# A three-stage block: the retention stage without loops, with pairs of abs tiles added on Pool before the den groups

### What does this kernel compute?

```python
qk  = jnp.einsum('bhqd,bhkd->bhqk', qr, kr) * mask[None]        # mask = decay^distance / sqrt(row sum)
den = jnp.clip(jnp.abs(qk).sum(-1, keepdims=True), 1.0, 50000.0)
qk  = qk / den
out = jnp.einsum('bhqk,bhkd->bhqd', qk, vr).transpose(0, 2, 1, 3)
mu, var = out.mean(-1, keepdims=True), out.var(-1, keepdims=True)
out = (out - mu) / jnp.sqrt(var + LN_EPS) * ln_g + ln_b
out = gelu(out.reshape(B, L, H * HD)) @ Wo.T
x   = x + out
```

### What was edited?

- A den group now covers either one key tile or two. For key tiles 2 and 3, and 6 and 7, of each phase Pool adds the two abs tiles (two additions of 128x1024 per pair), and one den group covers the sum. Tiles 6 and 7 of the last phase stay apart. Six den groups are left in a phase (seven in the last), at steps 2, 3, 5 and 7 and at steps 0 and 1 of the next phase.
- The abs buffers grow from 2 to 4 steps.
- The row scale is no longer multiplied into q. It goes into the bounds of the clip of den, a table; the clip is now two small DVE operations, and ACT copies q out of PSUM instead of DVE.
- The side tasks stand at other steps, and in all engines in another order: q at 0, num transpose 1, k 2, den transpose 3, out projection 4 and 5, v 6, z transpose 7; gelu one phase later.
- All hardware loops of the three stages are written out (a `for` in place of `Fori`), and the scratch memory of dynamic DMA is set to 1024 bytes.

```diff
-        absp = [sb(f"absp{n}", [128, 2, QC]) for n in range(4)]
+        absp = [[sb(f"absp{s}_{j}", [128, 2, QC]) for j in range(2)] for s in range(ABS)]
...
+    ABS = 4
+    def pairs(P):
+        return (2, 6) if P < PHASES - 1 else (2,)
+    def den_at(P):
+        if P < PHASES - 1:
+            return {2: (0,), 3: (1,), 5: (2, 3), 7: (4,), 8: (5,), 9: (6, 7)}
+        return {2: (0,), 3: (1,), 5: (2, 3), 6: (4,), 7: (5,), 8: (6,), 9: (7,)}
...
 # TensorE
-            def sums(b, i, first):
...
-                pe.wait_ge(abs_ready, 2 * STEPS * b + 2 * i + 2)
+            def sums(steps):
...
+                if len(steps) == 2:
+                    pe.wait_ge(pair_added, 2 * pair_of[steps[0]] + 2)
+                else:
+                    pe.wait_ge(abs_ready, 2 * steps[0] + 2)
                 for h in range(4):
...
+                    mm = nc.tensor.matmul(den[32 * h:32 * h + 32, :], ones[:], absp[steps[0] % ABS][h // 2][:, h % 2, :],
+                                          start=first, stop=(n + 1 == units_done(P)))
                 mm.then_inc(den_done, 1)
...
+            for S in range(KT * PHASES):
+                for part in range(2):
+                    if S + 1 < KT * PHASES:
+                        scores(S + 1, part)
+                    side_tasks(S // KT, S % KT, part)
+                if S in units_at:
+                    sums(units_at[S])
+                weighted(S)
+            for S in range(KT * PHASES, KT * PHASES + 2):
+                sums(units_at[S])
...
 # DVE
-                nc.vector.tensor_tensor(t1[:].rearrange("p (a b) -> p a b", b=32), pA[:].rearrange("p (a b) -> p a b", b=32),
-                                        rsc[:, g, CROWS * c:CROWS * c + CROWS].unsqueeze(2).to_broadcast([128, CROWS, 32]),
-                                        ALU.mult).then_inc(t1_ready, 1)
-                nc.vector.tensor_scalar(dent[:], nT_A[:, :, 0], 1.0, 50000.0, ALU.max, ALU.min).then_inc(den_ready, 1)
+                nc.vector.tensor_tensor(dent[:], nT_A[:, :, 0], bounds[:, 0, P % 4, :], ALU.max).then_inc(den_floor, 1)
+                dve.wait_ge(den_floor, P + 1)
+                nc.vector.tensor_tensor(dent[:], dent[:], bounds[:, 1, P % 4, :], ALU.min).then_inc(den_ready, 1)
...
 # ACT
+            def absolute(S, j):
+                act.wait_ge(prod_ready, 2 * S + j + 1)
+                before = S - ABS
+                if before >= 0:
+                    if before in pair_of and before - 1 in pair_of and pair_of[before] == pair_of[before - 1]:
+                        act.wait_ge(pair_added, 2 * pair_of[before] + j + 1)
+                    else:
+                        act.wait_ge(den_done, unit_of[before] + 1)
+                nc.scalar.activation(absp[S % ABS][j][:], prod[2 * (S % 2) + j][:], ACT.Abs).then_inc(abs_ready, 1)
...
 # Pool
+            def add_pair(S, j):
+                pool.wait_ge(abs_ready, 2 * (S + 1) + j + 1)
+                nc.gpsimd.tensor_tensor(absp[S % ABS][j][:], absp[S % ABS][j][:], absp[(S + 1) % ABS][j][:],
+                                        ALU.add).then_inc(pair_added, 1)
...
+            for P in range(PHASES):
+                if P > 0 and 6 in pairs(P - 1):
+                    add_pair(KT * (P - 1) + 6, 0)
+                    add_pair(KT * (P - 1) + 6, 1)
+                if has_q(P):
+                    rotate_cos(prep_q(P), (P + 1) % 2)
+                    rotated(prep_q(P))
+                    low(prep_q(P), *stacks_before_q(P))
+                if has_kv(P):
+                    rotate_cos(prep_k(P), P % 2)
+                add_pair(KT * P + 2, 0)
+                if has_kv(P):
+                    rotated(prep_k(P))
+                add_pair(KT * P + 2, 1)
+                if P > 0:
+                    scale_heads(P - 1)
+                if has_gn(P):
+                    group_rstd(P // 4 + 1)
+                if has_kv(P):
+                    low(prep_k(P), *stacks_before_k(P))
+            scale_heads(PHASES - 1)
...
 # in every engine of attention and experts
-            with pe.Fori(1, B - 1) as b:
+            for b in range(1, B - 1):
                 body(b, False, False)
```

More of the change, by code:

```diff
@@ L48, in layer0 @@
[L48 to L61, removed]
@@ new lines, in layer0, with units_done @@
+    units = sorted((KT * P + at, tuple(KT * P + s for s in steps)) for P in range(PHASES) for at, steps in den_at(P).items())
+    units_at = {at: steps for at, steps in units}
+    unit_of = {s: n for n, (_, steps) in enumerate(units) for s in steps}
+    pair_steps = [KT * P + s for P in range(PHASES) for s in pairs(P)]
+    pair_of = {s + d: n for n, s in enumerate(pair_steps) for d in range(2)}
+    def units_done(P):
+        return max(unit_of[KT * P + s] for s in range(KT)) + 1 if P >= 0 else 0
@@ new lines, in has_q, with has_kv, has_gn, outs @@
+    def has_q(P):
+        return P + 1 < PHASES
+    def has_kv(P):
+        return P // 2 + 1 < 2 * B
+    def has_gn(P):
+        return P % 4 == 1 and P // 4 + 1 < B
+    def outs(P):
+        b = P // 4 - 1
+        if b < 0:
+            return []
+        return {0: [(b, 0, 0)], 1: [(b, 0, 1)], 2: [(b, 1, 0), (b, 1, 1)], 3: []}[P % 4]
+    a_tasks = ["gn1", "gn2", "k", "v", "q", "v'", "k'"]
+    b_tasks = []
+    for P in range(PHASES):
+        a_tasks += [("q", P)] if has_q(P) else []
+        a_tasks += [("k", P)] if has_kv(P) else []
+        a_tasks += [("dT", P - 1)] if P else []
+        a_tasks += [("gn1", P), ("gn2", P)] if has_gn(P) else []
+        a_tasks += [("v", P)] if has_kv(P) else []
+        b_tasks += [("nT", P - 1)] if P else []
+        b_tasks += [("o", *o) for o in outs(P)]
+        b_tasks += [("zT", P - 1)] if P else []
@@ L69, in layer0, with prep_q, prep_k @@
+    a_tasks += [("dT", PHASES - 1)]
+    b_tasks += [("nT", PHASES - 1), ("o", B - 1, 0, 0), ("o", B - 1, 0, 1), ("zT", PHASES - 1), ("o", B - 1, 1, 0),
+                ("o", B - 1, 1, 1)]
+    a_order = {t: n for n, t in enumerate(a_tasks)}
+    b_order = {t: n for n, t in enumerate(b_tasks)}
+    o_order = {t[1:]: n for n, t in enumerate(t for t in b_tasks if t[0] == "o")}
+    def prep_q(P):
+        return 3 + 2 * P
+    def prep_k(P):
+        return 4 + 2 * P
     with ExitStack() as ctx:
@@ L180, in body, with load_x, store_x @@
-            def body(b, first, last):
-                if not last:
+            def load_x(b, c, half):
+                if b or c:
+                    sp.wait_ge(xo_out[half], 16 * (2 * b + c))
+                t0 = QC * c + 256 * half
+                sp.dma_start(xo[half][:], x[b, t0:t0 + 256, :].rearrange("(t p) e -> p t e", p=128)).then_inc(xo_in[half], 16)
+            def store_x(b, c, half):
+                sp.wait_ge(o_added, o_order[b, c, half] + 1)
+                t0 = QC * c + 256 * half
+                sp.dma_start(x1[b, t0:t0 + 256, :].rearrange("(t p) e -> p t e", p=128), xo[half][:]).then_inc(xo_out[half], 16)
@@ L183, in body @@
+            for P in range(PHASES):
+                b, p = P // 4, P % 4
+                if p == 0 and b + 1 < B:
                     sp.wait_ge(xn_ready, 2 * b + 2)
                     sp.dma_start(raw[:], xT[b + 1].rearrange("(k p) t -> p k t", p=128)).then_inc(x_in, 16)
[L185 to L188, removed]
@@ L199, in body @@
[L199 to L206, removed]
@@ L208, in _ @@
[L208 to L218, removed]
+                if has_q(P):
+                    stack(prep_q(P), qst[(P + 1) % 2][:, :, :], QUADS["q"], q_stacked)
@@ new lines, in _ @@
+                if p == 1 and b > 0:
+                    load_x(b - 1, 1, 0)
+                if p == 2 and b > 0:
+                    load_x(b - 1, 1, 1)
+                if p == 3:
+                    load_x(b, 0, 0)
+                    load_x(b, 0, 1)
+                if has_kv(P):
+                    stack(prep_k(P), kst[(P // 2 + 1) % 2][:, :, QC * (P % 2):QC * (P % 2) + QC], QUADS["k"], k_stacked[P % 2])
+                for o in outs(P):
+                    store_x(*o)
+            for half in range(2):
+                store_x(B - 1, 0, half)
+                load_x(B - 1, 1, half)
@@ L220, in _ @@
+            for half in range(2):
+                store_x(B - 1, 1, half)
+            for half in range(2):
+                sp.wait_ge(xo_out[half], 32 * B)
         @block.tensor
@@ L223, in _, with a_free @@
             pe.wait_ge(made, NMADE)
[L225 to L230, removed]
+            def a_free(task):
+                before = a_tasks[a_order[task] - 1]
+                if before == "k'":
                     pe.wait_ge(t1_ready, 3)
[L232 to L235, removed]
+                elif before[0] == "q":
+                    pe.wait_ge(t1_ready, prep_q(before[1]) + 1)
+                elif before[0] == "k":
+                    pe.wait_ge(t1_ready, prep_k(before[1]) + 1)
@@ L236, in a_free @@
                 elif before[0] == "v":
[L237 to L241, removed]
-                else:
[L243 to L249, removed]
```

(226 more changed lines are left out.)

441 lines of the change are left out of this document (129 added, 312 removed).

### What does the profiler show before the change?

How to read it: one execution, slowest core, us unless ns; L and a number is a source line. 1 busy time by engine, 2 the same in 40 slices (tenths; PEclk the granted TensorE clock), 3 DMA queues, 4 the chain that set the end, 5 groups by cost and what they waited for, 6 DMA issues and landing times. The chain is left out here.

```text
span 2622.4 us, 43895 instructions
## 1 busy us (share of the span) xinstructions
PE 2512.7 (96%) x15328; PEld 1786.7 (68%) x15328; DVE 1834.2 (70%) x2847; ACT 1449.9 (55%) x2044; POOL 517.6 (20%) x444
## 2 busy tenths in 40 slices
PE   5999999999999999979999969999999999999999
PEld 2444444444444444369999958888888888888888
DVE  4878777777777777657777757666666666666665
ACT  2666565566566566636566545555555555555554
POOL 2333333333333333201212110000000000000000
PEclk8999999999999999989999979999999999999999
DMA  6232222222232222123223143000000000000000
GB/s 233 51 85 60 77 62 79 65 72 75 56 85 59 83 59 70 49 71 111 82 77 115 49 146 106 18 24 24 18 23 24 24 24 24 24 24 24 24 17 16
DMA packets 116786, 157.95 MB, mean 60 GB/s; under 512 B 16272, under 2 KB 82328, under 8 KB 116384
## 3 DMA queue, kind: packets, MB, share of 16 engines
q1 hardware_dynamic: 116640, 156.01, 20.1%
HBM read 72.03 MB, written 33.59 MB: 40 GB/s over the span
## 5 line engine op out<-in xcount | busy, mean ns | idle before, releaser
L488 DVE TENSOR_TENSOR l_prod<-l_scores,l_window 128x1024 f32<-128x1024 f32 x512 | 615.6, 1218 | 220.7 <-PE l_scores L325 186.0
L679 ACT ACTIVATE l_absp<-l_prod 128x1024 f32<-128x1024 f32 x512 | 521.9, 1053 | 282.8 <-PE l_den L350 233.6
L1696 ACT ACTIVATE e_r<-e_h,e_bn,e_rs 128x512 f32<-128x512 f32 x512 | 399.4, 781 | 485.7 <-PE e_h L1547 484.5
L325 PE MATMUL l_scores<-l_qst,l_kst 96*128 96x512 f32 x1024 | 369.3, 457 | 27.9 <-DMA l_qst<-l_lo 12.0
L325 PEld LDWEIGHTS l_scores<-l_qst,l_kst 96*128 96x128 f32 x1024 | 167.4, 190 | 288.3 <-issue 147.9
L1547 PE MATMUL e_y<-e_whi,e_h2lo 128*128 128x256 f32 x1024 | 289.8, 283 | 0.0
L1546 PE MATMUL e_y<-e_wlo,e_h2hi 128*128 128x256 f32 x1024 | 289.7, 283 | 0.0
L1545 PE MATMUL e_y<-e_whi,e_h2hi 128*128 128x256 f32 x1024 | 289.2, 282 | 0.1
L350 PE MATMUL l_den<-l_absp,l_ones 128*32 128x512 f32 x2048 | 274.7, 609 | 0.0
L339 PE MATMUL l_num<-l_prod,l_v 128*32 128x512 f32 x2048 | 269.3, 598 | 0.0
L1791 DVE CAST e_h1hi<-e_r 128x512 fp32r<-128x512 f32 x256 | 111.2, 434 | 224.3 <-ACT e_r L1696 220.2
(11 more groups left out here) (191 smaller groups left out, 4472.2 us busy)
## 6 DMA issues: line engine op xcount, KB each, us to landing
l_kst<-l_hi SPq DMA_DIRECT2D x256, 64.0 KB, 2.0
l_qst<-l_hi SPq DMA_DIRECT2D x256, 64.0 KB, 2.0
l_raw<-in_xT SPq DMA_DIRECT2D x8, 1024.0 KB, 5.6
l_kst<-l_lo SPq DMA_DIRECT2D x128, 64.0 KB, 2.0
l_qst<-l_lo SPq DMA_DIRECT2D x128, 64.0 KB, 2.0
l_xo<-in_x SPq DMA_DIRECT2D x32, 256.0 KB, 2.8
x_scratch<-l_xo SPq DMA_DIRECT2D x32, 256.0 KB, 2.3
l_xr<-x_scratch SPq DMA_DIRECT2D x8, 1024.0 KB, 8.0
```

Source lines behind the costliest of these rows:

```text
L325: mm = nc.tensor.matmul(sc[j][:, s, :], kst[g][0:96, h, 128 * kt:128 * kt + 128], qst[c][0:96, h, :], start=True, stop=True)
L488: nc.vector.tensor_tensor(prod[n % 4][:], sc[j][:], win[:, 4 * g + 2 * j:4 * g + 2 * j + 2, w0:w0 + QC], ALU.mult).then_inc(prod_ready, 1)
L679: nc.scalar.activation(absp[n % 4][:], prod[n % 4][:], ACT.Abs).then_inc(abs_ready, 1)
L1696: nc.scalar.activation(r[m][:], p[m][:], ACT.Relu, bias=bn_[layer][1][:, m, e:e + 1], scale=rs[layer][:, m, e:e + 1]).then_inc(done, 1)
```

### How fast was the old version?

| | |
|---|---|
| median of 3 runs | 2624.17 us (2622.93 to 2625.43) |
| the profiled execution | 2624.51 us, its span 2622.4 us |
| PE / DVE / ACT / POOL busy | 2512.7 / 1834.2 / 1449.9 / 517.6 us |
| granted TensorE clock, mean | 0.984 |
| instructions | 43895 |

### What did the forecast say?

TensorE was taken to set the pace in the retention stage. Savings of 55 us (den groups) and 10 (loops), less 5 (DVE), made 60 us, near 2564 us, with a range from 2544 to 2592.

### Faster or slower?

About level: a run takes 0.37% less time than it did.

| | before | after |
|---|---|---|
| median | 2622.93 us (2619.16 to 2625.43) | 2612.11 us (2610.17 to 2619.32) |
| profiled execution, its span | 2624.51, 2622.4 us | 2612.95, 2611.2 us |
| granted TensorE clock, mean | 0.984 | 0.977 |

The ratio is 0.9963, with a 95% interval of 0.9946 to 0.998: a small gain, under half a per cent but clear of the noise, of about 11 us where 60 were forecast.

A forecast was written before the change was run, and what follows sets the result against it.

The forecast's parts named there:

- 63 den groups off TensorE: Retention stage: two den groups fewer in 31 phases, one in the last, at 0.88 us each on TensorE, saving 55 us.
- the loops: Retention batch loop: unrolling removes most of TensorE's 11.6 us of issue waits ahead of scores, saving 10 us.
- a loss of 5 for DVE: Phases without an out projection, key tile 4: DVE's two products of 1.218 us set the step's length, costing 5 us.
- nothing for Pool's additions: Retention phases: 126 additions bring Pool near 23 us of 32 per full phase, not the bound, so no cost.
- its fixed order: Pool's order delays the pair sum or scaled heads: 3.5 us per phase, adding 112 us, about 2671 us; slower 0.06.
- The rival: Follow-up theory: new side-task order overloads DVE between products; 2600 to 2612 us even without additions; no chance given.
- The narrower theory: Follow-up theory: DVE's second clip delays key tile 5's products; leaving it out gives 2570 to 2592 us; no chance given.
- The layout: New layout and order of side tasks in the retention stage: the forecast sum had no term for it, 0 us.

### Why was the prediction wrong?

The forecast was 2564 us (2544 to 2592); the kernel takes 2612.1. The sum had a gain of 55 us for 63 den groups off TensorE, a gain of 10 for the loops, a loss of 5 for DVE, and nothing for Pool's additions because Pool had room. The last term and the first were too good by 50 and 24 us; loops and layout gave 23 us more than forecast and hid part of that. So the direction was right only through loops and layout: the den groups for pairs with their additions on Pool, the idea of the change, made the kernel 24 us slower (2588.0 to 2612.1 us). The single steps add up, from the kernel before at 2621.4 us (measured beside these runs; 2622.9 beside the result):

| step | measured | forecast |
|---|---|---|
| loops of all stages written out | -22.5 (2599.0) | -10 |
| new layout and order of tasks, eight den groups two steps behind | -10.9 (2588.0) | 0 |
| two den groups fewer per phase, no additions | -25.8 (2562.2) | -50 (55 less 5) |
| Pool's 126 additions, and TensorE's wait for them | +49.9 (2612.1) | 0 |

**The main cause: the additions on Pool cost 49.9 us, and the sum had them at nothing.** The changed kernel takes 2612.1 us; with the additions left out and the same groups on TensorE it takes 2562.2. The step that failed is "Pool has room, so its additions cost nothing". Pool's load is indeed no bound (93.19 us busy in 136), and I had named its fixed order as the risk, as something that TensorE waits for, but gave a slower kernel 6 in 100. What I did not see is that Pool reaches the other engines in two ways.

- *Through DVE.* With the additions kept but no den group waiting for their sums, 29.5 us of the 49.9 stay (2591.7 us). DVE operations that read two SBUF tiles take longer beside an addition: the second clip operation, 128x16, has a median of 1026 ns in the changed kernel and 208 without the additions, and in one phase it ends together with Pool's operation (565.52 beside 565.49 us); a subtraction of 128x2 behind the group means has 1193 and 161 ns. The products, with one input in PSUM, keep 1215 ns. The Trainium skill says this on the page "SBUF — State Buffer", section "Who interferes with whom": a DVE instruction with two SBUF inputs contends with a GpSimd instruction that reads SBUF, and the second to issue is blocked until the first has ended. The trace agrees, with those numbers. The delay is handed on to TensorE: from 60 to 1120 us it waited 27.5 us for products ahead of scores where it waited 19.1 without the additions, and 9.4 us for the group means where it waited 0.8.
- *Through the pair's sum and the clock.* The other 20.4 us go when the den group no longer waits for the sum. The waits themselves are short, 7.8 us in 15 times. But the granted clock falls to 1.2 GHz behind some of TensorE's waits: a den group took 1.93 us instead of 1.06, the num group behind it 1.80 instead of 1.04. In the retention stage from 60 us on, TensorE stood at 1.2 GHz for 53 us in the changed kernel, 17 without the wait for the sum and 7 without the additions.

Counted along the profiles instead, the additions delay the end of the retention stage by 49.2 us: 17.0 in waits for DVE, 7.8 in waits for the sum, and by estimate 23 (half of the 46 us more at half the clock) for the clock. That leaves 1 us. About half of the price is thus the clock behind short waits, of either kind. That the DVE route carries the 29.5 us is argued from these waits and lengths; a kernel whose DVE operations avoid Pool's additions was not run.

The rival, that the new order of side tasks on DVE is to blame whatever Pool does, falls: without the additions the same order takes 2562.2 us, and with eight groups and no additions it is 10.9 us faster than the old order, loops written out in both. The narrower theory that the second clip operation alone carries the loss fell too: with it left out the kernel took 2614.3 us, and TensorE waited longer for the sum (12.4 us instead of 5.7 between 292 and 972 us). How the 29.5 us divide between the clip and the group means was not run apart; the second clip operations are some 26 us longer in all, the subtractions 7.

**The den groups were over-sized.** 55 us was the time of 63 groups at 0.88 us on TensorE, less 5 for DVE. 25.8 us came back. TensorE was the bound by its own busy time, but in the steps that lost a group DVE's products came next: with the groups gone, weight loads for scores waited for products 107 times (97.8 us) between 292 and 972 us, with them 41 times (35.0 us), and the matmuls of scores stood idle for products 19.1 us instead of 3.5. That idle time is about half of what is missing from the 55 us; the rest was not placed. The forecast had DVE as the limit in one kind of step only.

**The loops were under-sized.** The term was taken from the visible waits of 11.6 us ahead of scores; 22.5 us came, 18 of them in the retention stage. From num to scores across one jump it was 3.72 us instead of 0.97, and TensorE stood at 1.2 GHz for 9 us of the stage instead of 20, by estimate worth 5 us; waits and clock make 17 of the 18. The other 4 us lie in attention and experts and stay open: the time at 1.2 GHz there varied from 38 to 52 us between kernels whose code for these stages is the same, which hides so small a gain.

**The layout was left at nothing** and gained 10.9 us. How much of that is the other order of tasks, the row scale out of q or the den groups' larger lag is open, since these were not run apart.

That 2562.2 us is so near the forecast of 2564 is chance: loops and layout gave 23 us more than forecast, the groups 24 less.

### What carries over to other kernels?

Work moved to an engine that has room is not free: ask whom the new operations share a port with, and what the bound engine will now wait for. Here 29.5 of 49.9 us stayed even when the bound engine waited for no result of the new operations, and in the traces they held up small operations of a third engine, on which it did wait; and about half of the whole was not idle time but the lower clock that followed short waits. And once a group of the bound engine is taken away, set the next engine's time per step beside what is left in every step, and not in the emptiest alone; here a saving of 55 us on TensorE was worth 26.

### What did the runs show of the hardware?

- A DVE operation of 128x16 with both inputs in SBUF took up to 1926 ns beside Pool's additions (median 1026), and a median of 208 without them; one of 128x2 took 1193 and 161 ns. In the other direction, an addition that began while DVE multiplied two SBUF tiles took 2.85 us, and the next one, beside a product with one input in PSUM, 2.40.
- TensorE lost 1.9 to 2.7 us at each of five jumps of a hardware loop (11.6 us), though the profile shows nothing that it waited for; written out, that wait was gone.
- After 1.5 us of idle time in three pieces within 3 us TensorE's clock was granted at half, and the next two groups took 1.93 and 1.80 us. It did not happen behind every such wait: two phases of the changed kernel at the same place of their batches took 36.5 us with a stretch at 1.2 GHz and 35.0 without. One program, that with a single clip operation, took 2593 us at a mean clock of 0.986 and 2614 at 0.978.
